# A four-layer transformer block on one core: where the attention's last product runs, how weights arrive, and how sums are parted

## The chip, the cores and the metric

One core of a Trainium2 chip runs the kernel. The metric is the device time of one execution in microseconds (us), lower is better. Five engines work side by side, each through its own list of instructions in order: PE (TensorE, the matrix products; its weight loads are shown apart as PEld), DVE (VectorE), ACT (ScalarE), POOL (GpSimd) and SP (SyncE, which here only starts DMA transfers). They meet through semaphores: an instruction that waits holds up all that is behind it in its engine's list.

## What is computed

128 sequences of 64 tokens with 128 features (`x`), one condition vector per sequence (`cond`), a context of 64 tokens per sequence (`ctx`) and a mask. Four layers follow one another, all in float32. Cut to what matters here:

```
x = layer0(x, cond, ctx)      # softmax over ctx, router over 3 experts, gate
for L in 1, 2, 3:
    x = x + [gate *] proj( attention(norm(x)) )              # self-attention, 16 heads of 8
    x = x + proj( attention(norm(x), ctx [, mask in L1]) )   # cross-attention
    x = x + [gate *] mlp( norm(x) )                          # 128 -> 512 -> 128
attention: o[q] = sum_k exp(s[q,k]) v[k] / sum_k exp(s[q,k])
```

The norms are scaled and shifted by tables made from `cond` and the weights. So there are six attentions for each sequence, named 1s, 1x, 2s, 2x, 3s, 3x (s self, x cross).

## The kernel before

**Set-up.** A first block of instructions loads all weights, in 69 DMAs: SP starts 41 for the matrices, ACT one small DMA for each of 28 bias vectors (`cols`), whose elements of 4 bytes go to one partition each. PE, DVE and ACT wait until every one has landed (`loaded`). Layer 3's weights come in as they are stored and are turned on the chip: 24 transposes on PE (L746), each copied out by DVE (L798). Beside these, small weight products are folded (L735 on PE, L776 on ACT). Then come 25 table products (PE L758, DVE L815), biases passed on, and the router's rows by sequence, which SP writes to DRAM (L724), waits for, and reads back into all partitions (L727). DVE clears buffers (`vb`, `pd`, `km`, L783 to L789) before the weights are there. A barrier of all engines ends the block.

**Main block.** The 128 sequences are cut into 32 visits (groups) of 4 sequences, 256 tokens, and five of them are under way at a time, in five sets of buffers (`NS`). A visit consists of some 260 pieces, each on one engine. The order of the pieces on each engine is not found at run time: it is written out in a table, `PLACES` (a place for each kind of piece and visit), and the PSUM banks each piece uses stand in `SPOTS`. Each engine emits its pieces in that order and waits for what they need.

The end of an attention, for each of 32 x 6 = 192, is this chain of pieces:

- `mix` (PE, L937): values and sums of the exponentials, in one product; `mixed` (ACT, L1055) copies it to `G.mixed`, two rows of 256 to a partition, where numerators and sums alternate by partition
- `part` (SP, L1063): DMAs that part the two, numerators to `G.parted[:, 0]`, sums to `G.parted[:, 1]`
- `rec` (ACT, L1069 and L1071): the reciprocal of the sums, exp(-ln)
- `oT` (DVE, L1136): numerators times reciprocals, 128 x 256, written to the buffer `qT` as well, so it shows under that name
- `p` (PE, L856 or L864): the projection

Other pieces that the text speaks of: `km` (SP, L1094) and `kp` (POOL, L1103, two instructions) build the masked keys; `ap` (POOL, L1001, two instructions) applies five of the eleven norms; `b` (POOL, L1148) adds a bias to x, 128 x 256; `spread0` (SP) writes and reads router probabilities; `pen` (DVE, L1535) makes the penalties from the mask. ACT loads another function table (L956, L1472, L1299) where its order goes from exp and ln to silu, gelu or tanh and back.

Of the kernel before, what the change touches and what calls it, by code (L numbers as in the profile page):

```python
# [13 lines left out]
S = 64  # L14
# [490 lines left out]
def build(nc, io, known):  # L505
# [3 lines left out]
    with ExitStack() as ctx:  # L509
# [71 lines left out]
        for i, w in enumerate((w1, w2, w3)):  # L581
            w["mod"] = spare[:, 6 * i:6 * i + 6, :]
# [42 lines left out]
        def vector_in(name):  # L625
            a, n = COLS[name]
            v = io[name]
            if len(v.shape) == 2:
                v = v.rearrange("e r -> (e r)")
# [1066 lines left out]
```

## Time and profile before

| | |
|---|---|
| median of 3 runs | 2492.49 us (2483.46 to 2496.09) |
| profiled execution | 2491.69 us, of which its span is 2489.9 us |
| set-up, to the first instruction of the main block | 49.8 us |
| weights landed, PE's first instruction | 30.5 us |
| PE / DVE / ACT / POOL busy over the span | 89% / 81% / 81% / 27% |
| mean granted TensorE clock | 0.985 of full speed |

The span runs from the first to the last instruction of the profiled execution. The chain that ended last is followed back from the last instruction, at each step to what released it. A busy PE is not PE at its peak, since its matmuls overlap and their ends are modelled.

### The profile page before, as it was taken

The numbers are of one execution on the slowest core, as the hardware profiler recorded it, in microseconds if no ns is written. First come the engines' busy times: TensorE is split into PE (matmuls) and PEld (weight loads), VectorE is DVE, ScalarE is ACT, GpSimd is POOL, SyncE is SP. The second block draws the span as 40 slices with busy tenths as digits, with TensorE's granted clock in tenths as the row PEclk, the third lists the DMA queues.
The fourth block names the chain that finished last, engine by engine and source line by source line (L and its number), as shares of the span: only waits on it lengthen the run. The fifth ranks groups of instructions, "written<-read, shape, count | busy, mean of one in ns | idle before, by whom it ended". The sixth has DMA issues, their size and how long they took to land.

```text
span 2489.9 us, 78678 instructions
## 1 busy us (share of the span) xinstructions
PE 2203.7 (89%) x31388; PEld 1764.1 (71%) x31388; DVE 2006.2 (81%) x4538; ACT 2004.5 (81%) x4426; POOL 683.6 (27%) x804
## 2 busy tenths in 40 slices
PE   4988898999999989999998999988989999998876
PEld 3765777777777767777776777777777777776654
DVE  5777888888888888888788888887888888888754
ACT  2887888888888878888788888887888888887864
POOL 1123322223222223322232322322322322322211
PEclk9999999999999999999999999999999999999987
DMA  5110111111111111111111111110111111110100
GB/s 132 35 40 29 42 40 39 47 34 34 49 36 42 38 41 36 34 44 42 35 45 35 45 46 34 38 42 28 44 45 36 40 42 38 33 41 28 36 27 22
DMA packets 138852, 100.62 MB, mean 40 GB/s; under 512 B 39616, under 2 KB 133760, under 8 KB 138496
## 3 DMA queue, kind: packets, MB, share of 16 engines
q1 hardware_dynamic: 129984, 95.55, 12.1%
q8 instruction: 258, 4.23, 0.7%
q10 hardware_dynamic: 8512, 0.03, 0.2%
q14 instruction: 98, 0.80, 0.1%
HBM read 28.29 MB, written 4.29 MB: 13 GB/s over the span
## 4 chain that ended last, share of the span: by engine, by line
PE 48%; ACT 27%; DMA 7%; DVE 7%; SPq 4%; issue 4%; POOL 1%; DVEq 0%; ACTq 0%; POOLq 0%
PE psum L879 10%; PE psum L921 7%; PE psum L856 7%; PE psum L906 6%; DMA wide<-wide 5%; PE psum L937 5%; ACT xn L1019 4%; SPq L1063 4%; ACT wide L1047 3%; ACT wide L1472 3%; PE psum L951 2%; PE psum L1010 2%; ACT L956 2%; ACT L1472 2%; ACT wide L1055 2%
## 5 line engine op out<-in xcount | busy, mean ns | idle before, releaser
L1103 POOL TENSOR_SCALAR km<-kT,konst 128x256 f32<-128x256 f32 x384 | 355.2, 936 | 1078.4 <-DVE kT L1083 457.2
L1047 ACT ACTIVATE wide<-psum 128x1024 f32<-128x1024 f32 x384 | 386.5, 1017 | 53.4 <-PE psum L921 51.3
L1127 DVE TENSOR_REDUCE mx<-psum 128x16 f32<-128x1024 f32 x320 | 389.1, 1216 | 47.4 <-PE psum L906 45.6
L921 PE MATMUL psum<-konst,wide 128*128 128x128 f32 x3072 | 406.1, 277 | 17.6 <-DVE wide L1129 15.3
L1129 DVE TENSOR_TENSOR wide<-psum,mx 128x1024 f32<-128x1024 f32 x320 | 391.7, 1224 | 11.0
L921 PEld LDWEIGHTS psum<-konst,wide 128*128 128x128 f32 x3072 | 351.9, 142 | 57.8 <-DVE wide L1129 26.5
L1001 POOL TENSOR_SCALAR wide<-x,mv,rstd 128x128 f32<-128x128 f32 x256 | 207.0, 815 | 587.5 <-ACT rstd L984 587.4
L1019 ACT ACTIVATE xn<-psum,table 128x64 f32<-128x64 f32 x896 | 287.0, 406 | 44.1 <-PE psum L1010 42.4
L906 PE MATMUL psum<-km,qT 32*64 32x256 f32 x6144 | 218.6, 391 | 54.9 <-DMA km<-kT 18.0
L937 PE MATMUL psum<-wide,vb 128*32 128x64 f32 x12288 | 213.6, 221 | 23.1 <-ACT wide L1047 14.0
L937 PEld LDWEIGHTS psum<-wide,vb 128*32 128x32 f32 x12288 | 183.5, 110 | 69.4 <-issue 18.6
L1156 DVE TENSOR_TENSOR x<-psum,x 128x256 f32<-128x256 f32 x320 | 133.1, 417 | 92.3 <-PE psum L871 36.6
L906 PEld LDWEIGHTS psum<-km,qT 32*64 32x64 f32 x6144 | 123.7, 132 | 102.2 <-ACT wide L1071 16.7
L956 ACT ACT_TABLE_LOAD x135 | 173.2, 1283 | 11.8 <-PEq L820 9.5
L1069 ACT ACTIVATE wide<-wide 128x256 f32<-128x256 f32 x192 | 79.7, 415 | 125.6 <-DMA wide<-wide 124.6
L1010 PE MATMUL psum<-konst,wide 128*128 128x128 f32 x704 | 146.8, 291 | 29.3 <-POOL wide L1001 10.2
L993 DVE TENSOR_SCALAR wide<-x,mv,rstd 128x128 f32<-128x128 f32 x384 | 123.5, 365 | 51.7 <-ACT rstd L984 49.5
L1472 ACT ACTIVATE wide<-psum,cols 128x256 f32<-128x256 f32 x384 | 156.5, 474 | 9.7 <-PE psum L879 7.6
L1041 ACT ACTIVATE vb<-psum 64x256 f32<-64x256 f32 x384 | 154.9, 403 | 11.1 <-PE psum L890 4.5
L973 DVE BATCH_NORM_STATS2 stats<-x 128x6 f32<-128x128 f32 x640 | 154.3, 283 | 9.0 <-PEq L820 0.9
L1136 DVE TENSOR_TENSOR qT<-wide 128x256 f32<-128x256 f32 x192 | 81.9, 429 | 90.1 <-ACT wide L1071 88.6
L1010 PEld LDWEIGHTS psum<-konst,wide 128*128 128x128 f32 x704 | 80.7, 143 | 89.2 <-issue 23.4
(223 smaller groups left out, 4537.6 us busy)
## 6 DMA issues: line engine op xcount, KB each, us to landing
wide<-wide SPq DMA_DIRECT2D x768, 64.0 KB, 1.9
wide<-probs_by_expert SPq DMA_DIRECT2D x32, 384.0 KB, 3.6
km<-kT SPq DMA_DIRECT2D x384, 32.0 KB, 1.8
x<-in_x_dram SPq DMA_DIRECT2D x32, 128.0 KB, 2.5
ctx<-in_ctx_dram SPq DMA_DIRECT2D x32, 128.0 KB, 2.3
out_dram<-x SPq DMA_DIRECT2D x32, 128.0 KB, 2.0
w0e<-in_L_xcond_e_w_dram SPq DMA_DIRECT2D x4, 384.0 KB, 5.6
mask<-in_mask_BxS_bf_dram SPq DMA_DIRECT2D x64, 8.0 KB, 3.3
```

The source lines that it names most:

```text
L879: ins = pe.matmul(b[:, n * T:(n + 1) * T], w, m, start=(i == 0), stop=(i == len(pairs) - 1))
L906: ins = pe.matmul(b[64 * b2:64 * b2 + 64, r % 2, p * 256:p * 256 + 256].rearrange("q (j k) -> q j k", j=JH), G.qT[rows, tok:tok + S], G.km ...
L921: ins = pe.transpose(b[:, p, t:t + 128], G.ss[:, 2 * c + rr, a:a + 128], ident)
L937: ins = pe.matmul(b[32 * m:32 * m + 32, a:a + S], G.vb[:, b2, p, m, odd].rearrange("k i s -> k (i s)"), G.pT[:, m // 2, p, (2 * m + odd) % ...
L956: act.add_instruction(mybir.InstLoadActFuncSet(name=nc.get_next_instruction_name(), act_func_set_id=number, ins=[], outs=[]))
L1010: ins = pe.transpose(b[:, t * 128:(t + 1) * 128], out[:, t, :], ident)
L1019: act.activation(dst[:, q * S:(q + 1) * S], tile(name)[:, q * S:(q + 1) * S], ACT.Identity, scale=table[:, scale, seq:seq + 1], bias=table ...
L1047: act.activation(G.pT[:, c].rearrange("k p h q -> k p (h q)"), two_banks(name), ACT.Exp, scale=SCALE)\
L1103: pool.tensor_scalar(G.km[:, j, :], G.kT[:], konst[:, K_OWN + j:K_OWN + j + 1], None, ALU.mult)\
L1127: dve.tensor_reduce(top, heads(s), AX_X, ALU.max).then_inc(*tick("dve", ("max", G.n, tag, c)))
L1129: dve.tensor_tensor(heads(ss), heads(s), top.unsqueeze(3).broadcast_to((128, 2, 2 * JH, S)), ALU.subtract)\
L1472: act.activation(G.hid[:, c, :], tile(name)[:, k * T:(k + 1) * T], func, bias=col(b1, c))\
```

## The change

Four things change together.

1. `oT` moves from DVE to POOL: the same `tensor_tensor` on the same operands.
2. `part` is two DMAs of 128 KB in place of four of 64 KB; the same bytes go to the same places.
3. Set-up: the weights are packed on the host, with Layer 3 already turned, all vectors in one array `columns`, and each layer's matrices side by side (`layer1`, `layer2`, `layer3`). The 24 transposes with their copies, the nine folds that were mere transposes and the condition's transpose are gone. Only ten loads are waited for at first (`loaded`); `mods` (18 blocks), `projs`, x, ctx, masks and the layers have semaphores of their own. PE waits for a layer, for x, ctx at their first use in the main block. The masks are started by ACT after its folds, `pd` and `km` are cleared by POOL. The router's rows are made first of all tables, and SP writes them to DRAM after it has started all its loads.
4. `PLACES` and `SPOTS` hold another sequence, made for these pieces (the planner's cost of `part` is 1.3 in place of 2.4, and `oT` has POOL's 0.72).

```diff
-            for s in range(2):
-                for odd in range(2):
-                    sp.dma_start(G.parted[odd:128:2, s, :], G.mixed[s:128:2, odd, :]).then_inc(parted[G.stream], 16)
+            for s in range(2):
+                sp.dma_start(G.parted[:, s, :], G.mixed[s:128:2, :, :]).then_inc(parted[G.stream], 16)
...
-            act.wait_ge(parted[G.stream], 64 * copies(G, tag))
+            act.wait_ge(parted[G.stream], 32 * copies(G, tag))
...
-        def dve_mix(dve, G, tag):
-            dve.wait_ge(parted[G.stream], 64 * copies(G, tag))
-            dve.wait_ge(*done("rec", G.n, tag))
-            dve.tensor_tensor(G.oT[:], G.parted[:, 0, :], G.parted[:, 1, :], ALU.mult).then_inc(*tick("dve", ("oT", G.n, tag)))
+        def pool_mix(pool, G, tag):
+            pool.wait_ge(parted[G.stream], 32 * copies(G, tag))
+            pool.wait_ge(*done("rec", G.n, tag))
+            pool.tensor_tensor(G.oT[:], G.parted[:, 0, :], G.parted[:, 1, :], ALU.mult).then_inc(*tick("pool", ("oT", G.n, tag)))
...
-            put(G, "part" + tag, "sp", 2.4, lambda sp: sp_part(sp, G, tag), "mixed" + tag, lag=1.7)
+            put(G, "part" + tag, "sp", 1.3, lambda sp: sp_part(sp, G, tag), "mixed" + tag, lag=1.7)
-            put(G, "oT" + tag, "dve", DVE_256, lambda dve: dve_mix(dve, G, tag), "rec" + tag)
+            put(G, "oT" + tag, "pool", POOL_ADD, lambda pool: pool_mix(pool, G, tag), "rec" + tag)
...
+        from_sp = [(fold[:, 0:n_turned, :], io["turned"]), (w0e1[:], io["experts"]), (w0g1[:], io["gate"])]
+        from_act = [(condT, io["condT"]), (cols[:], io["columns"]), (konst[:], io["consts"]), (w0r[:], io["router"]),
+                    (w0o[:], io["L0_xcond_out_w"]), (w0g2[:], io["L0_xcond_gate_w2"]),
+                    (rbias[:], io["L0_xcond_router_b"].rearrange("(o e) -> o e", o=1).broadcast_to((128, NE)))]
...
+                for dst, src in from_sp:
+                    sp.dma_start(dst, src).then_inc(loaded, 16)
+                sp.dma_start(mods, io["mods"]).then_inc(mods_in, 16)
+                sp.dma_start(projs[:], io["projs"]).then_inc(projs_in, 16)
+                for G in groups:
+                    sp.dma_start(G.x[:], token_rows(x_rows, G.n)).then_inc(x_in, 16)
+                    sp.dma_start(G.ctx[:], token_rows(c_rows, G.n)).then_inc(ctx_in, 16)
+                for L in layers:
+                    sp.dma_start(layers[L][:], io[f"layer{L}"]).then_inc(layer_in[L], 16)
                 sp.wait_ge(*done("route seq"))
                 with nc.allow_non_contiguous_dma("router rows by sequence parity"):
                     sp.dma_start(route_dram.rearrange("b p e -> p b e"), route_seq[:]).then_inc(route_out, 16)
...
+                with nc.allow_non_contiguous_dma("masks by sequence"):
+                    for G in groups:
+                        for b2 in range(2):
+                            act.dma_start(*mask_rows(G, b2)).then_inc(masks_in, 16)
+            @block.gpsimd
+            def _(pool):
+                for G in groups:
+                    pool.memset(G.km[:], 0.0)
+                    pool.memset(G.pd[:], 0.0).then_inc(*tick("pool", ("keys cleared", G.n)))
...
+        def layer_loaded(pe, G, L):
+            if G.n < NS:
+                pe.wait_ge(layer_in[L], 16)
```

## Rows read from the trace of the kernel before

**Rows 1.** The page, part 1: busy us, share of the span, instructions.

```profile
PE 2203.7 (89%) x31388; PEld 1764.1 (71%) x31388; DVE 2006.2 (81%) x4538; ACT 2004.5 (81%) x4426; POOL 683.6 (27%) x804
```

**Rows 2.** Busy by stretch: us, PE, PEld, DVE, ACT, POOL, clock, DMA, GB/s.

```profile
2.00:30.00 28.00, 0.00 (x0) 0.00 (x0) 12.30 (x25) 1.28 (x1) 0.00 (x0) 1.00 1.07 246
...
400.00:2300.00 1900.00, 1735.67 (x25167) 1396.03 (x25156) 1589.19 (x3581) 1591.34 (x3526) 548.92 (x642) 0.99 0.12 39
...
2400.00:2489.90 89.90, 62.32 (x668) 47.08 (x668) 42.44 (x92) 44.69 (x98) 12.58 (x15) 0.79 0.08 25
```

**Rows 3.** The chain that ended last: shares by engine, then by line.

```profile
PE 48%; ACT 27%; DMA 7%; DVE 7%; SPq 4%; issue 4%; POOL 1%; DVEq 0%; ACTq 0%; POOLq 0%
...
by line: PE psum L879 10.2%; PE psum L921 7.4%; PE psum L856 7.3%; PE psum L906 5.6%; DMA wide<-wide 5.4%; PE psum L937 5.2%; ACT xn L1019 4.1%; SPq L1063 4.0%; issue 3.6%; ACT wide L1047 3.5%; ACT wide L1472 2.8%; PE psum L951 2.5%; PE psu
```

**Rows 4.** Timeline, set-up: start us, us, engine, line, operation [idle before].

```profile
30.46 0.47 PE L742 MATMUL psum<-konst,x 128*128 128x128 f32 x1 [30.46 <-DMA wide<-in_L_xcond_ffn_w_dram]
...
41.86 0.58 SPq L724 DMA_DIRECT2D route_by_parity<-route_seq  x1
43.69 1.14 SPq L727 DMA_DIRECT2D route_tok<-route_by_parity  x2
...
48.33 0.56 DVE L818 COPY bias_tok<-psum 128x384 f32<-128x384 f32 x1 [0.22 <-PE psum L763]
49.79 1.28 ACT L956 ACT_TABLE_LOAD   x1 [9.48 <-PEq L820]
```

**Rows 5.** DMA queues and issues: count, KB each, median us to landing.

```profile
q10 hardware_dynamic: 8512, 0.03, 0.2%
...
wide<-wide SPq DMA_DIRECT2D x768, 64.0 KB, 1.9
...
out_dram<-x SPq DMA_DIRECT2D x32, 128.0 KB, 2.0
...
route_tok<-route_by_parity SPq DMA_DIRECT2D x2, 64.0 KB, 2.9
```

**Rows 6.** Line L770, the small vector loads from ACT during set-up.

```profile
DMA to landing us min/median/max: 2.1/5.5/7.6
```

**Rows 7.** Waits over the whole span: us in total, times, longest.

```profile
ACT wide L1069 <- DMA wide<-wide: 124.6, 89, 5.0
...
DVE qT L1136 <- ACT wide L1071: 88.6, 81, 5.9
...
PE psum L906 <- DMA km<-kT: 18.0, 10, 3.2
```

**Rows 8.** Timeline of one attention's end, from parting to projection.

```profile
1040.25 2.39 SPq L1063 DMA_DIRECT2D wide<-wide  x4
...
1043.06 3.43 SPq L1094 DMA_DIRECT2D km<-kT  x4
...
1043.96 0.42 ACT L1069 ACTIVATE wide<-wide 128x256 f32<-128x256 f32 x1 [1.05 <-DMA wide<-wide]
...
1044.93 0.42 DVE L1136 TENSOR_TENSOR qT<-wide 128x256 f32<-128x256 f32 x1 [1.57 <-ACT wide L1071]
...
1045.92 0.45 PE L856 MATMUL psum<-qT,w1proj 128*128 128x256 f32 x1
```

**Rows 9.** Lines L1136, L1148, L1103, L1001, L789: duration ns min/median/max.

```profile
L1136 DVE TENSOR_TENSOR qT<-wide x192: 403/424/660, 102.8 to 2471.9; 128x256 f32<-128x256 f32 x192
...
L1148 POOL TENSOR_TENSOR x<-x,bias_tok x96: 720/728/963, 109.2 to 2475.8; 128x256 f32<-128x256 f32 x96
...
L1103 POOL TENSOR_SCALAR km<-kT,konst x384: 909/922/1334, 83.9 to 2449.4; 128x256 f32<-128x256 f32 x192
...
L1001 POOL TENSOR_SCALAR wide<-x,mv,rstd x256: 781/793/1067, 52.0 to 2447.7; 128x128 f32<-128x128 f32 x128
...
L789 DVE MEMSET km<- x5: 912/912/912, 3.2 to 16.3; 128x1024 f32 x5
```

**Rows 10.** The page, part 5: ACT's table loads at one line.

```profile
L956 ACT ACT_TABLE_LOAD x135 | 173.2, 1283 | 11.8 <-PEq L820 9.5
```

More of the change, by code:

```diff
@@ L528, in build @@
         w0g1, w0g2, w0o = sb("w0g1", [128, 3, D]), sb("w0g2", [128, D]), sb("w0o", [128, D])
-        w1 = {n: sb("w1" + n, [128, k, D]) for n, k in (("qkv", 3), ("proj", 1), ("q", 1), ("kv", 2), ("cproj", 1), ("fc1", 4), ("fc2", 4))}
-        w2 = {n: sb("w2" + n, [128, k, D]) for n, k in (("qkv", 3), ("proj", 1), ("q", 1), ("kv", 2), ("cproj", 1), ("fc1", 4), ("fc2", 4))}
-        w3 = {n: sb("w3" + n, [128, k, D]) for n, k in (("qkv", 3), ("proj", 1), ("q", 1), ("kv", 2), ("cproj", 1), ("fc1", 4), ("fc2", 4), ("rot", 4))}
+        projs = sb("projs", [128, len(_PROJS), D])
+        layers = {L: sb(f"layer{L}", [128, sum(n for _, n in blocks), D]) for L, blocks in _LAYERS.items()}
+        weights = {}
+        for L, blocks in _LAYERS.items():
+            at = 0
+            weights[L] = {}
+            for name, n in blocks:
+                weights[L][name] = layers[L][:, at:at + n, :]
+                at += n
+        for i, (L, name) in enumerate(_PROJS):
+            weights[L][name] = projs[:, i:i + 1, :]
+        w1, w2, w3 = (weights[L] for L in (1, 2, 3))
         table = sb("table", [128, NM, B])
@@ L733, in pe_fold @@
                     pe.wait_ge(*done("folded", n - 3))
-                b = bank[4 + n % 3][:, 0:dst.shape[-1]]
-                ins = pe.transpose(b, w, ident) if rhs is None else pe.matmul(b, w, rhs, start=True, stop=True)
-                ins.then_inc(*tick("pe", ("fold product", n)))
+                pe.matmul(bank[4 + n % 3][:, 0:dst.shape[-1]], w, rhs, start=True, stop=True).then_inc(*tick("pe", ("fold product", n)))
             @block.tensor
             def _(pe):
-                pe.wait_ge(loaded, 16 * (n_sp + n_act))
-                pe.wait_ge(*done("router pad"))
-                pe.transpose(bank[7][:, 0:B], visits[NS].x[:, 0, :], ident).then_inc(*tick("pe", ("cond",)))
-                for n, (w, i) in enumerate(blocks):
+                pe.wait_ge(loaded, 16 * n_loads)
+                pe.matmul(bank[7][:, 16:20], condT, w0r[:, 2, :], start=True, stop=True).then_inc(*tick("pe", ("route product",)))
+                for n, (m, w, rhs, _, _) in enumerate(tables):
+                    if n == from_mods:
+                        pe.wait_ge(mods_in, 16)
+                        pe.wait_ge(*done("silu cond"))
                     if n >= 4:
-                        pe.wait_ge(*done("turned", n - 4))
-                    pe.transpose(bank[n % 4][:, 0:D], stage[:, n, :], ident).then_inc(*tick("pe", ("turn", n)))
+                        pe.wait_ge(*done("table", n - 4))
+                    pe.matmul(bank[n % 4][0:w.shape[-1], 0:B], w, rhs, start=True, stop=True).then_inc(*tick("pe", ("table product", n)))
                     if n < len(folds):
                         pe_fold(pe, n)
-                pe.wait_ge(*done("silu cond"))
-                pe.matmul(bank[7][:, 16:20], condT, w0r[:, 2, :], start=True, stop=True)
+                pe.wait_ge(projs_in, 16)
                 for n, (w, v, _) in enumerate(passed):
@@ L753, in _ @@
                 ins.then_inc(*tick("pe", ("passed",)))
-                pe.wait_ge(*done("turned", len(blocks) - 1))
-                for n, (m, w, rhs, _, _) in enumerate(tables):
-                    if n >= 4:
-                        pe.wait_ge(*done("table", n - 4))
-                    pe.matmul(bank[n % 4][0:w.shape[-1], 0:B], w, rhs, start=True, stop=True).then_inc(*tick("pe", ("table product", n)))
                 pe.wait_ge(*done("biases passed"))
@@ L767, in _ @@
             def _(act):
-                with nc.allow_non_contiguous_dma("per-feature vectors"):
-                    for dst, src in vectors:
+                with nc.allow_non_contiguous_dma("router bias to all rows"):
+                    for dst, src in from_act:
                         act.dma_start(dst, src).then_inc(loaded, 16)
-                act.wait_ge(*done("condT"))
+                act.wait_ge(loaded, 16 * n_loads)
                 act.activation(silT, condT, ACT.Silu).then_inc(*tick("act", ("silu cond",)))
-                act.wait_ge(*done("silu cond"))
                 for n, (w, rhs, dst, bias) in enumerate(folds):
@@ L787, in _ @@
                         dve.memset(G.vb[rows].rearrange("k b p m o i s -> k (b p m o) i s")[:, :, own, 1], 1.0)
-                    dve.memset(G.pd[:], 0.0)
-                    dve.memset(G.km[:], 0.0)
-                dve.memset(w0r[:, :, 3:4], 0.0).then_inc(*tick("dve", ("router pad",)))
-                dve.wait_ge(loaded, 16 * (n_sp + n_act))
-                dve.wait_ge(*done("cond"))
-                dve.tensor_copy(condT, bank[7][:, 0:B]).then_inc(*tick("dve", ("condT",)))
-                dve.wait_ge(*done("condT"))
-                dve.tensor_scalar(col("L0_xcond_gate_b2"), col("L0_xcond_gate_b2"), 0.5, None, ALU.mult)
-                for n, (w, i) in enumerate(blocks):
-                    dve.wait_ge(*done("turn", n))
-                    dve.tensor_copy(w3[w][:, i, :], bank[n % 4][:, 0:D]).then_inc(*tick("dve", ("turned", n)))
-                dve.wait_ge(*done("turned", len(blocks) - 1))
-                half = HD // 2
-                for n, (w, i) in enumerate(rot_of):
-                    src = w3[w][:, i, :].rearrange("p (h t d) -> p h t d", h=RG, t=2)
-                    dst = w3["rot"][:, n, :].rearrange("p (h t d) -> p h t d", h=RG, t=2)
-                    dve.tensor_scalar(dst[:, :, 0, :], src[:, :, 1, :], -1.0, None, ALU.mult)
-                    dve.tensor_copy(dst[:, :, 1, :], src[:, :, 0, :])
-                dve.wait_ge(*done("passed"))
-                for n, (_, _, b) in enumerate(passed):
-                    ins = dve.tensor_tensor(b, b, bank[7][:, 2 * n:2 * n + 1], ALU.add)
-                ins.then_inc(*tick("dve", ("biases passed",)))
+                dve.wait_ge(loaded, 16 * n_loads)
+                dve.tensor_scalar(col("L0_xcond_gate_b2"), col("L0_xcond_gate_b2"), 0.5, None, ALU.mult)
+                dve.wait_ge(*done("route product"))
                 dve.tensor_copy(route_seq[:, NE:4], bank[7][:, 16 + NE:20])
@@ L816, in _ @@
                         .then_inc(*tick("dve", ("table", n)))
+                dve.wait_ge(*done("passed"))
+                for n, (_, _, b) in enumerate(passed):
+                    ins = dve.tensor_tensor(b, b, bank[7][:, 2 * n:2 * n + 1], ALU.add)
+                ins.then_inc(*tick("dve", ("biases passed",)))
                 dve.wait_ge(*done("bias rows"))
@@ L1340, in put, with put_product @@
                                 [(full(t), n) for t, n in takes], [full(t) for t in gives], table, lag))
-        def put_product(G, name, tile_name, cost, mats, *after, wait=()):
+        def layer_loaded(pe, G, L):
+            if G.n < NS:
+                pe.wait_ge(layer_in[L], 16)
+        def put_product(G, name, tile_name, cost, mats, *after, wait=(), layer=None):
             def emit(pe):
+                if layer is not None:
+                    layer_loaded(pe, G, layer)
                 for w in wait:
@@ L1387, in queries @@
             if L < 3:
-                put_product(G, "q" + tag, (tag, "q"), PE_MM, [(wq, G.xn[:])], before, wait=[ready])
+                put_product(G, "q" + tag, (tag, "q"), PE_MM, [(wq, G.xn[:])], before, wait=[ready], layer=L)
                 put(G, "qT" + tag, "act", ACT_BIAS, lambda act: act_out(act, G, (tag, "q"), G.qT[:], bq, ("qT", G.n, tag)),
@@ L1399, in keys @@
             if L < 3:
-                put_product(G, "k" + tag, (tag, "k"), PE_MM, [(wk, src[:])], *before, wait=[ready])
+                put_product(G, "k" + tag, (tag, "k"), PE_MM, [(wk, src[:])], *before, wait=[ready], layer=L)
             else:
@@ L1645, with packed @@
     "L3_xcond_q_w", "L3_xcond_k_w", "L3_xcond_v_w", "L3_xcond_ca_out_w", "L3_xcond_ffn_w1", "L3_xcond_ffn_w2"]
+_LAYERS = {1: [("qkv", 3), ("q", 1), ("kv", 2), ("fc1", 4), ("fc2", 4)],
+           2: [("qkv", 3), ("q", 1), ("kv", 2), ("fc1", 4), ("fc2", 4)],
+           3: [("qkv", 3), ("proj", 1), ("q", 1), ("kv", 2), ("cproj", 1), ("fc1", 4), ("fc2", 4), ("rot", 4)]}
+_PROJS = [(1, "proj"), (2, "proj"), (1, "cproj"), (2, "cproj")]
+def packed(arrays):
+    p = "L0_xcond_"
+    w = {n: arrays[n] for n in arrays}
+    chunks = lambda a: a.reshape(-1, 128, a.shape[-1]).transpose(1, 0, 2)
+    halves = lambda a: a.reshape(128, -1, 128)
+    whole = lambda *parts: np.ascontiguousarray(np.concatenate(parts, axis=1))
+    out = {"x": w["x"], "ctx_1024": w["ctx_1024"], "mask_BxS2_bf0": w["mask_BxS2_bf0"], "consts": w["consts"]}
+    for n in ("router_b", "out_w", "gate_w2"):
+        out[p + n] = w[p + n]
+    out["condT"] = np.ascontiguousarray(w["cond_1024"].T)
+    out["columns"] = whole(*[w[n].reshape(-1, 128).T for n in COLS])
+    out["turned"] = whole(*[w[p + n].T[:, None] for n in ("Wq", "Wk", "Wv")],
+                          *[w[p + "e_w2"][e, c * 128:c * 128 + 128].T[:, None] for e in range(NE) for c in range(2)])
+    out["experts"] = np.ascontiguousarray(w[p + "e_w1"].reshape(NE, 3, 128, 2 * D).transpose(2, 0, 1, 3))
+    out["gate"] = whole(chunks(w[p + "gate_w1"]))
+    out["router"] = np.ascontiguousarray(np.pad(chunks(w[p + "router_W"]), ((0, 0), (0, 0), (0, 1))))
+    out["mods"] = whole(halves(w["L1_xcond_ada_w"]), halves(w["L2_xcond_W_mod"]), *[halves(w[f"L3_xcond_ln{i}_w"].T) for i in (1, 2, 3)])
+    out["projs"] = whole(*[halves(w[n]) for n in ("L1_xcond_sa_proj_w", "L2_xcond_W_proj", "L1_xcond_ca_proj_w", "L2_xcond_W_cproj")])
+    for L, names in ((1, ("ada", "qkv_w", "q_w", "kv_w", "fc1_w", "fc2_w")), (2, ("W_mod", "W_qkv", "W_qc", "W_kvc", "W_mlp1", "W_mlp2"))):
+        parts = [w[f"L{L}_xcond_{n}"] for n in names[1:]]
+        out[f"layer{L}"] = whole(*[halves(a) for a in parts[:-1]], chunks(parts[-1]))
+    l3 = {n: w[f"L3_xcond_{n}"].T for n in ("qkv_w", "sa_out_w", "q_w", "k_w", "v_w", "ca_out_w", "ffn_w1", "ffn_w2")}
+    swap = np.arange(128).reshape(RG, 2, 16)[:, ::-1].reshape(-1)
+    turned = [l3["qkv_w"][:, 0:128], l3["qkv_w"][:, 128:256], l3["q_w"], l3["k_w"]]
+    out["layer3"] = whole(*[halves(l3[n]) for n in ("qkv_w", "sa_out_w", "q_w", "k_w", "v_w", "ca_out_w", "ffn_w1")],
+                          chunks(l3["ffn_w2"]), *[a[:, swap][:, None] for a in turned])
+    return out
@@ L1685 @@
         arrays[n] = np.ascontiguousarray(a)
+    arrays = packed(arrays)
     found = {}
```

103 lines of the change are left out of this document (27 added, 76 removed), and 717 rows, old and new, of tables (PLACES, SPOTS, turned).

## The prediction

> **What bounds the kernel now.** I read the page's busy shares first [rows 1]: PE 89%, DVE and ACT 81% each, POOL 27%. No engine is the bound alone; three in-order engines hold each other up. The stretches [rows 2] split the span in three. In set-up, to 30 us, PE does nothing: it waits for loads that move 246 GB/s. In the steady stretch from 400 to 2300 us PE is busy 1736 of 1900 us (91%), DVE and ACT 84% each, so 164 us of PE's time are all that better order can win there. In the last 90 us PE is busy 69%, at a mean granted clock of 0.79. Then the chain that ended last [rows 3]: PE 48%, ACT 27%, and from the attention's end the landing of partings (5.4%, 134 us) and their issue by SP (4.0%, 100 us). At 1.9 us a landing [rows 5] that is some 70 of the 192 partings. Last the waits [rows 7]: ACT stands 124.6 us at the parted sums, 89 times; DVE 88.6 us at the reciprocal behind it. One instance shows the cost [rows 8]: four issues take 2.39 us, ACT idles 1.05 us, DVE 1.57 us, and PE's projection comes 5.7 us after the first issue.
>
> **Set-up.** The main block starts at 49.8 us [rows 4]. Of this, 30.5 us is loading, then 18.4 us work to the end of the copy at 48.89 (48.33 + 0.56), then 0.9 us barrier. The router rows are read back by 43.69 + 1.14 + 2.9 = 47.7 [rows 4, 5], close behind.
>
> After the change the first ten loads hold 2.34 MB (blocks of 65,536 bytes: 9 turned, 18 experts, 3 gate; 0.37 MB from ACT). At 246 GB/s from 2 us [rows 2] they land at about 11.5 us. Of the 18.4 us of work, PE's transposes (30.46 to 39.9, 9.4 us) go; some 9 us of tables and copies stay, the 13 folds beside them: compute is done at about 21 to 23 us. ACT then starts ten mask DMAs, of 0.6 us each. DVE has less to clear. POOL's: a memset of 1024 columns lies between DVE's 0.91 us and four times POOL's 256-column instruction, 3.7 us [rows 9]; with `pd`, five turns are 6 to 23 us. I take the slow end, and all of it hides behind what follows; without that cover it would end at about 24 us, still below it.
>
> That cover is SP. It starts all its loads, 7.86 MB (120 blocks), before the router's write. If the write goes behind them, it starts when 8.23 MB have moved: 33.5 us at 246 GB/s, less 5 us for the 8512 packets of four bytes that are gone (0.2% of 2490 us [rows 5]), plus 2: 30.5. It lands 1.8 us later (41.86 to 43.69 [rows 4]), the read takes 1.14 + 2.9, the barrier 0.9: the main block starts at 37.2, a gain of 12.6. If it need not queue, ACT's masks set the end, about 26 us: a gain of 24. If packed rows move no faster and the route still waits longest, 5 is the low end. I take 12.6, by the vector loads: they are of 0.5 to 3 KB, yet landed after 5.5 us in the median and 7.6 at most, against 2.1 at best [rows 6]; a small transfer does wait here. The Trainium skill (DMA: Bandwidth & Descriptors, Queues, rings and completion order) says that on each DMA engine descriptors of one ring are consumed in ring order, which is the 12.6; without that rule the sum would be 11 us lower. The trace agrees only so far as these latencies go.
>
> The new waits at first use cost nothing: x, ctx and the layers lie ahead of the router's write in SP's queue, so they are there before the main block. DVE's wait for the masks sits third in its list, with all of DVE behind it; issued by 27 us, landed by some 31, it is over by then.
>
> **The attention's end, 192 times.** SP: four issues at 0.6 us (2.39 [rows 8]) become two, -1.2 us if a 128 KB issue costs as one does now, 0 if it costs two. Landing: 1.9 us at 64 KB, 2.0 at 128 KB [rows 5]: +0.1. `oT`: POOL's only `tensor_tensor`, of the same shape, takes 0.728 us, DVE's 0.424 [rows 9]: +0.3. Net -0.8 us, between -1.2 and +0.4. Over the 70 partings on the chain that is -56 us, ends -84 and +28. It can't all arrive: the chain passes on to PE and ACT, which are over 80% full. By the places in the diff, steady visits have 3.0 PE pieces between `part` and `rec`, where before there were 3.8: the new sequence spends most of the saved time at once. I take a third, -19.
>
> Queued behind `part` on SP is often `km` (in [rows 8] its issue follows 0.4 us after); PE waited 18 us for such copies [rows 7]. They come 1.2 us earlier; this is within the ends above.
>
> **DVE and POOL.** DVE loses 192 x 0.424 = 81 us of work and the 88.6 us in which it stood at the reciprocal [rows 7]. By DVE's 7% of the chain [rows 3] that is 170 x 0.07 = 12; half of it I counted with the partings: -6. Ends 0 and -35. POOL gains 140 us: 27% becomes 33%. POOL now stands and waits at the reciprocal, with a `kp` pair (101 of 191 places) or an `ap` pair (42) next behind it; their users are covered by POOL's idle 67%, and by 18.7 PE pieces between `kp` and scores in the mean. If that cover fails, see the slower rival.
>
> ACT's order has 275 changes of function table in place of 271: 4 x 1.283 = 5 us [rows 10], at ACT's 27% of the chain: +1.4. The tail repeats the same pattern with fewer visits; by the places its shape is unchanged, and I give it nothing of its own.
>
> **The sum.** The profiled execution took 2491.7 (median 2492.5): 2491.7 - 12.6 - 19 - 6 + 1.4 = 2455.5, so 2455.
>
> **The rivals.**
> - *The partings give most of what the chain shows.* -56 from them, -24 in set-up: 2491.7 - 80 + 1 = 2413; with the whole -35 of DVE, 2378. For it: ACT stood 89 times. Against: the shorter distance in places.
> - *The sequence gives nothing.* A 128 KB issue costs two, or the chain just passes to PE: 2491.7 - 12.6 = 2479.
> - *Nothing at all.* Loads packed otherwise move no faster, the route's round trip ends at 45 us, and the sequence gives nothing: 2487. This is also the case in which the change doesn't do what it says.
> - *POOL is late: slower.* The plan costs an `ap` pair at 0.9 and a `kp` pair at 1.4 us; the rows give 1.59 and 1.84 [rows 9]. An `oT` that comes up behind one is late by up to that pair. In the diff 136 of 192 `oT` follow such a pair, and in steady visits 36 of 138 have at most one PE piece between `oT` and `p` to cover it, 50 of 192. At a whole pair each: 50 x 1.75 = 87 us; with half, 44, and set-up's gain: 2491.7 - 12.6 + 44 = 2523. It decides once over 8 of these come a whole pair late beyond what the sequence wins. For it: POOL's list can't be passed. Against: POOL idles three quarters of the time, and the median cover is 5 PE pieces, where DVE's `oT` had 3.
> - *A lock between DVE and POOL.* The rows show POOL's `tensor_tensor` at 963 ns and its copies at 1334 against medians of 728 and 922 [rows 9], so some are held up by 0.24 to 0.41 us. On the 50 uncovered that is at most 20 us, which would eat the -19: 2475. The Trainium skill (SBUF — State Buffer, Who interferes with whom) says that a DVE instruction with two SBUF inputs and a GpSimd one that reads SBUF exclude each other for a whole instruction, which speaks against this move; but the moved product was itself such an instruction on DVE, and the trace shows the medians close to the minima.
>
> **How the numbers follow.** Forecast, 2425 to 2470: 0.50. Partings give most, below 2425: 0.18. Sequence gives nothing or the lock eats it, 2470 to 2480: 0.14. Nothing at all, 2480 to 2504: 0.10. POOL late, above 2504: 0.08. For eight in ten I leave out the slower rival and the upper half of "nothing", and the lower half of the large gain: 2412 to 2486. A measurement of this kernel can tell about 0.5% from no change, 12.5 us: faster is below 2480, 0.82; within it 0.10; slower 0.08.
>
> **What would show each step.** First instruction of the main block near 37 us, and SP's router write landing at about 32; near 26 it didn't queue. Two issues a parting of about 1.2 us in sum, landing near 2.0; ACT's wait at L1069 under 124.6. `oT` on POOL at 0.73 us; DVE busy near 1925 us, POOL near 820. PE's idle in the steady stretch below 164 of 1900. Wrong would be: PE waiting for POOL at the projection by more than some 30 us in all, or ACT's wait at the parted sums as large as before.

## The result, and the profile after

The kernel after the change takes 2376.02 us in the median of 4 runs (2374.70 to 2385.36), the one before, run beside it, 2494.29 us: a ratio of 0.9542 (95% interval 0.9504 to 0.9580). The change wins 118 us, where 37 were forecast. The profiled execution of after took 2375.34 us.

The page of after, part 1 (busy us, share of the span, instructions; to be read against [rows 1]), and part 4, the chain that ended last, shares by engine [rows 3]:

```profile
PE 2194.4 (92%) x31356; PEld 1748.5 (74%) x31356; DVE 1941.4 (82%) x4304; ACT 1996.9 (84%) x4419; POOL 841.1 (35%) x1006
...
PE 50%; ACT 26%; DVE 17%; issue 3%; DMA 1%; POOL 1%; SPq 0%; DVEq 0%; ACTq 0%; POOLq 0%
```

The busy time of PE and ACT is within half a per cent of what it was; the same work lies in a shorter span. From the chain the partings are gone: transfers fell from 7% to 1%, SP's issue from 4% to 0. DVE took their place (7% to 17%).

The stretches [rows 2], columns as there:

```profile
2.00:30.00 28.00, 14.11 (x92) 13.33 (x92) 15.40 (x47) 5.41 (x15) 4.51 (x8) 0.99 0.84 299
2.00:25.40 23.40, 11.40 (x72) 10.89 (x73) 13.01 (x37) 5.41 (x15) 4.51 (x8) 1.00 0.96 350
400.00:2300.00 1900.00, 1796.01 (x26109) 1433.67 (x26108) 1602.62 (x3525) 1652.74 (x3670) 696.73 (x825) 1.00 0.13 40
```

PE works in set-up now, and in the steady stretch it idles 104 of 1900 us, where it idled 164. Sixty of 1900 us, over the whole main block, is the larger part of the gain.

The waits [rows 7]: us in total, times, longest. L1017 is the reciprocal on ACT, L1084 the product `oT`, L805 and L813 the projections.

```profile
POOL qT L1084 <- ACT wide L1019: 610.8, 140, 18.3
...
ACT wide L1017 <- DMA wide<-wide: 36.5, 32, 3.2
```

and who waited for `oT`, in PE's weight loads and in PE itself:

```profile
  PEld psum L805: 13.1, 18
  PEld psum L813: 13.1, 22
  PE psum L805: 5.8, 9
  PE psum L813: 5.8, 8
```

ACT's stand (its time of waiting) at the parted sums fell from 124.6 to 36.5 us, 89 times to 32. DVE no longer stands at the reciprocal; POOL does, for 611 us, and almost nobody waits for it.

Durations (ns min/median/max) of `oT` on POOL and of the two parting issues on SP [rows 8, 9], and the landing of these:

```profile
L1084 POOL TENSOR_TENSOR qT<-wide x192: 717/742/1752, 85.0 to 2355.8; 128x256 f32<-128x256 f32 x192
...
L1011 SPq DMA_DIRECT2D wide<-wide x384: 527/599/1586, 81.0 to 2352.2; - x192
...
DMA to landing us min/median/max: 2.0/2.1/3.9
```

An issue of 128 KB costs the 0.6 us that one of 64 KB cost: two take 1.20 us where four took 2.39.

The timeline of set-up [rows 4]:

```profile
14.00 0.59 PE L699 MATMUL psum<-w0r,qT 128*128 128x4 f32 x2 [14.00 <-DMA rbias<-in_L_xcond_router_b_dram]
...
15.45 0.63 SPq L684 DMA_DIRECT2D route_by_parity<-route_seq  x1
...
23.37 6.61 ACTq L733 DMA_DIRECT2D mask<-in_mask_BxS_bf_dram  x10
25.70 1.28 SPq L687 DMA_DIRECT2D route_tok<-route_by_parity  x2
28.59 0.56 DVE L765 COPY bias_tok<-psum 128x384 f32<-128x384 f32 x1 [1.03 <-PE psum L716]
31.31 1.28 ACT L905 ACT_TABLE_LOAD   x1 [7.68 <-PEq L767]
```

The main block starts at 31.31 us where it started at 49.79. Three things end within a microsecond or so: the last copy (29.15), ACT's mask issues (29.98) and the router's reads (the second is issued at 26.2 and lands 3.2 us after that, at 29.4).

### The profile page after: what moved, and what is told of

Its sections match the earlier page's. It is cut to its first block, busy times and chain, and to the rows that moved or that the text cites. A ratio compares the mean times of both kernels' runs of the same rounds, so it can differ in the third digit from the quotient of the medians.

```text
span 2373.6 us, 78154 instructions
## 1 busy us (share of the span) xinstructions
PE 2194.4 (92%) x31356; PEld 1748.5 (74%) x31356; DVE 1941.4 (82%) x4304; ACT 1996.9 (84%) x4419; POOL 841.1 (35%) x1006
## 4 chain that ended last, share of the span: by engine, by line
PE 50%; ACT 26%; DVE 17%; issue 3%; DMA 1%; POOL 1%; SPq 0%; DVEq 0%; ACTq 0%; POOLq 0%
PE psum L828 11%; PE psum L805 8%; PE psum L870 7%; PE psum L855 6%; PE psum L886 5%; DVE mx L1075 4%; ACT wide L996 4%; ACT xn L968 4%; DVE wide L1077 4%; ACT wide L1429 3%; PE psum L900 3%; PE psum L839 3%; ACT L1429 2%; ACT L905 2%; PE psum L959 2%
## 5 line engine op out<-in xcount | busy, mean ns | idle before, releaser
L1075 DVE TENSOR_REDUCE mx<-psum 128x16 f32<-128x1024 f32 x320 | 388.9, 1215 | 45.0 <-PE psum L855 43.4
L870 PE MATMUL psum<-konst,wide 128*128 128x128 f32 x3072 | 399.5, 275 | 17.6 <-DVE wide L1077 14.4
L870 PEld LDWEIGHTS psum<-konst,wide 128*128 128x128 f32 x3072 | 346.1, 141 | 63.2 <-DVE wide L1077 31.3
L1084 POOL TENSOR_TENSOR qT<-wide 128x256 f32<-128x256 f32 x192 | 152.2, 794 | 644.9 <-ACT wide L1019 610.8
L828 PE MATMUL psum<-xn,layer 128*128 128x256 f32 x1152 | 300.1, 394 | 20.2 <-ACT xn L968 17.0
L968 ACT ACTIVATE xn<-psum,table 128x64 f32<-128x64 f32 x896 | 287.6, 407 | 21.6 <-PE psum L959 19.3
L828 PEld LDWEIGHTS psum<-xn,layer 128*128 128x128 f32 x1152 | 207.2, 193 | 70.8 <-ACT xn L968 30.5
L855 PE MATMUL psum<-km,qT 32*64 32x256 f32 x6144 | 217.1, 388 | 22.5 <-ACT rstd L931 2.6
L855 PEld LDWEIGHTS psum<-km,qT 32*64 32x64 f32 x6144 | 122.2, 131 | 69.2 <-ACT wide L1429 8.5
L959 PE MATMUL psum<-konst,wide 128*128 128x128 f32 x704 | 143.3, 288 | 27.8 <-DVE wide L942 9.1
```

What stands on the lines that cost most here:

```text
L828: ins = pe.matmul(b[:, n * T:(n + 1) * T], w, m, start=(i == 0), stop=(i == len(pairs) - 1))
L855: ins = pe.matmul(b[64 * b2:64 * b2 + 64, r % 2, p * 256:p * 256 + 256].rearrange("q (j k) -> q j k", j=JH), G.qT[rows, tok:tok + S], G.km ...
L870: ins = pe.transpose(b[:, p, t:t + 128], G.ss[:, 2 * c + rr, a:a + 128], ident)
L968: act.activation(dst[:, q * S:(q + 1) * S], tile(name)[:, q * S:(q + 1) * S], ACT.Identity, scale=table[:, scale, seq:seq + 1], bias=table ...
L1075: dve.tensor_reduce(top, heads(s), AX_X, ALU.max).then_inc(*tick("dve", ("max", G.n, tag, c)))
```

## The experiments

### The parts, alone and together

All kernels here have the new set-up. The main block varies in three ways: the sequence (`PLACES`, `SPOTS`) of before or of after, `oT` on VectorE or GpSimd, four parting DMAs or two. Three theories were to be told apart: the operations give the gain in any order; the sequence gives it; neither does without the other.

The set-up alone: the kernel after with `PLACES` and `SPOTS` of the kernel before, and these two edits (the counts that ACT and `oT` wait for go back to 64 with the first):

```diff
-                sp.dma_start(G.parted[:, s, :], G.mixed[s:128:2, :, :]).then_inc(parted[G.stream], 16)
+                for odd in range(2):
+                    sp.dma_start(G.parted[odd:128:2, s, :], G.mixed[s:128:2, odd, :]).then_inc(parted[G.stream], 16)
...
-            put(G, "oT" + tag, "pool", POOL_ADD, lambda pool: pool_mix(pool, G, tag), "rec" + tag)
+            put(G, "oT" + tag, "dve", DVE_256, lambda dve: dve_mix(dve, G, tag), "rec" + tag)
```

> The new set-up alone: weights packed and waited for at first use, but the old sequence, the product on DVE and four parting DMAs. In the two profiles the main block starts 18.5 us earlier after the change (49.79 to 31.31). If set-up passes through to the end unchanged: 2494.3 - 18.5 = 2476. If some of the 118 us comes from the steady stretch running better because of the set-up (weights laid out otherwise in SBUF, other buffers): below 2465. If the late part of the loads or the masks now stand in the main block's way: above 2480. ACT's wait at the parted sums should stay near the 124.6 us of before.

Measured: 2479.73 us, ratio 0.9948 (0.9930 to 0.9966). The main block starts at 30.66 us here, 19.1 earlier than before, and some 15 us of these reach the end; ACT's stand at the parted sums is 125.0 us, as before.

Both operations in the old sequence: the old `PLACES` and `SPOTS` alone, without the two edits of the diff.

> New set-up, two parting DMAs and the product on GpSimd, but the old sequence. Theory 1 (the operations do it: the halved issue and the moved product take the stalls at the reciprocal out of ACT's and DVE's lists, whatever the order): 2400 to 2415, ACT's wait at the parted sums below 60 us. Theory 2 (the new order of pieces does it): 2465 to 2476, hardly better than the new set-up alone. Theory 3 (the operations are worth something only in an order that is made for them): 2440 to 2465, with PE waiting at the projection for GpSimd, whose late products the old order doesn't foresee.

Measured: 2506.88 us, ratio 1.0056 (1.0038 to 1.0074), slower than before. The third theory had the mechanism of the moved product, as the waits below show, but not the size. The other two are refuted as they stand; the runs with two DMAs alone show further down that the first holds for the parting.

The new sequence alone: the two edits of the diff, in the new `PLACES` and `SPOTS`.

> New set-up and the new sequence, but four parting DMAs and the product on DVE. Theory 1 (operations): 2475 to 2500, ACT's wait at the parted sums as large as the 124.6 us of before or larger, since the new order leaves only 3.0 PE pieces between parting and reciprocal where the old left 3.8. Theory 2 (sequence): 2390 to 2405. Theory 3 (both together): 2440 to 2475.

Measured: 2697.12 us, ratio 1.0817 (1.0795 to 1.0839), 217 us slower than with the old sequence. None of the theories had that.

After, with four DMAs:

> The kernel after the change with one part undone: four parting DMAs of 64 KB in place of two of 128 KB. If the halved issue is what frees ACT at the reciprocal, ACT's wait there goes from 36.5 us back to 100 or more and the time to 2420 to 2450 (1.2 us later for each parting on the path). If the moved product and the order carry the gain, 2376 to 2390.

Measured: 2451.12 us, ratio 0.9824 (0.9800 to 0.9848), with ACT's stand at 107.9 us: the halved parting is worth 75 us here.

The old sequence with two DMAs, `oT` on VectorE:

> New set-up, old sequence, product on VectorE as before; two parting DMAs instead of four is the one edit against the run of the set-up alone (2479.7 us). If the shorter parting is worth in any order what it is in the new one (2451.1 to 2376.0 with the product on GpSimd, 75 us): about 2405. If it is worth the third that the prediction took: 2461. If the chain only passes on to PE and ACT: 2475 to 2480. ACT's wait at the parted sums should fall from 125.0 us to about 44, the value of the old sequence with two DMAs and the product on GpSimd, whatever the time does.

Measured: 2385.77 us, ratio 0.9576 (0.9531 to 0.9620). This one edit brings the old kernel with its new set-up to within 10 us of the kernel after. Its steady stretch, and its stand at the sums:

```profile
400.00:2300.00 1900.00, 1775.54 (x26071) 1431.39 (x26059) 1637.37 (x3675) 1643.43 (x3648) 568.82 (x664) 1.00 0.13 40
```

```profile
ACT wide L1017 <- DMA wide<-wide: 51.1, 37, 3.1
```

and its chain by engine, from which the partings are gone as from that of after:

```profile
PE 57%; ACT 27%; DVE 9%; issue 3%; DMA 2%; SPq 0%; POOL 0%; DVEq 0%; ACTq 0%; POOLq 0%
```

The old sequence with `oT` on GpSimd, four DMAs:

> New set-up, old sequence, four parting DMAs; the product on GpSimd instead of VectorE is the one edit against the set-up alone (2479.7 us). If what made the old sequence with both edits slower (2506.9 us) is GpSimd's late product, it stands here without the shorter parting to cover it: 2530 to 2590, with PE's wait for the product above the 54 us that PE had there. If moving the product is free and the two DMAs are what the old order can't use: 2470 to 2485. If it relieves VectorE as the prediction has it: 2445 to 2474.

Measured: 2584.95 us, ratio 1.0374 (1.0333 to 1.0415): 105 us slower for the moved product. PE itself stands 62.4 us for it.

After, with `oT` on VectorE:

> The kernel after the change with one part undone: the product on VectorE, where the new sequence has it on GpSimd. With four DMAs that cost 246 us (2451.1 to 2697.1). If VectorE's standing at the reciprocal is the cause, two DMAs bring the reciprocal some 0.8 us earlier, and its stand falls from 223 us to 120 to 160: 2530 to 2600. If it is VectorE's extra work in a sequence that has no room for it, two DMAs give the same 75 us as on GpSimd: about 2622.

Measured: 2626.86 us, ratio 1.0545 (1.0502 to 1.0588). Two DMAs give 70 us, which is the second reading's number; DVE still stands 185.9 us at the reciprocal, where the first expected 120 to 160. The second reading's reason is not confirmed by that: the run with VectorE's extra work alone, further down, puts this work at 33 us.

All eight, with the new set-up, median us:

| sequence | `oT` on | four DMAs | two DMAs | two for four |
|---|---|---|---|---|
| of before | VectorE | 2479.7 | 2385.8 | -94 |
| of before | GpSimd | 2585.0 | 2506.9 | -78 |
| of after | VectorE | 2697.1 | 2626.9 | -70 |
| of after | GpSimd | 2451.1 | 2376.0 | -75 |

Read by column pairs, the parting is worth 70 to 94 us whatever lies around it. Read by rows, the sequence and the engine of `oT` are one part: either alone costs 105 to 241 us, the two together win 29 with four DMAs and 10 with two. For the 10 a second pair speaks, further down (2382.0 against 2377.3): that is at the edge of what can be told.

Why the moved product costs so much in the old sequence is seen in who waits for it. Old sequence, both operations (`oT` is L1084):

```profile
  PEld psum L813: 45.5, 39
  PE psum L813: 33.4, 26
  PEld psum L805: 29.7, 22
  PE psum L805: 20.8, 12
```

PE itself stands 54 us for GpSimd's product, where it stands 9.0 for VectorE's in the same order (two DMAs, 2385.8 us) and 11.6 for GpSimd's in the kernel after. ACT's stand at the normed rows is 98.5 us (27.0 and 19.3 in these two), DVE's at the scores 85.0 (35.7 and 43.4): both wait for PE, whose projections come late. By the places, visits 5 to 27 have 3.4 PE pieces between `oT` and the projection in the old order, 5.0 in the new one. And why the new sequence can't have the product on VectorE is seen in DVE's list, four DMAs (`oT` is L1085 there):

```profile
DVE qT L1085 <- ACT wide L1020: 223.1, 96, 9.4
...
PE psum L870 <- DVE wide L1078: 74.7, 36, 7.8
```

The new order has `oT` 1.1 DVE pieces behind the reciprocal in the mean of the same visits, the old one 2.3. On GpSimd, which has little else, an early place costs next to nothing (PE's 11.6 us); on DVE all that is behind it stands as well, the scores less their maxima (L1078), for which PE waits, among it.

Waiting is not the whole cost of these pairs; part of it is PE's own speed. The mean granted clock was 0.950 and 0.958 of full speed in the two runs with the new order and `oT` on VectorE, 0.954 and 0.969 in the two with the old order and `oT` on GpSimd, and 0.982 to 0.992 in the other four; PE's busy time was 2287, 2265, 2250 and 2218 us against 2177 to 2212 for the same instructions. One stretch shows it, new order, two DMAs, `oT` on VectorE: from 536 to 540 us the granted clock is 0.50, the lower of the two levels (1.2 in place of 2.4 GHz), after PE stood 5.87 us, and the same eight products take 1.94 us in place of 1.04:

```profile
530.57 1.04 PE L870 MATMUL psum<-konst,wide 128*128 128x128 f32 x8
537.47 1.94 PE L870 MATMUL psum<-konst,wide 128*128 128x128 f32 x8 [5.87 <-DVE wide L1077]
```

```profile
532.00:536.00 4.00, 0.00 (x0) 0.00 (x0) 1.49 (x2) 2.34 (x4) 0.00 (x0) 0.82 0.00 0
536.00:540.00 4.00, 2.53 (x10) 2.44 (x11) 2.32 (x7) 0.55 (x1) 0.00 (x0) 0.50 0.00 0
```

### Work or waiting on VectorE

```diff
+        def dve_extra(dve, G, tag):
+            if extras:
+                dve.wait_ge(*done(*extras[-1]))
+            extras.append(("extra", G.n, tag))
+            dve.tensor_tensor(idle_out[:], w0e1[:, 0, 0, :], w0e1[:, 0, 1, :], ALU.mult).then_inc(*tick("dve", extras[-1]))
...
+            put(G, "extra" + tag, "dve", DVE_256, lambda dve: dve_extra(dve, G, tag), "rec" + tag)
```

> The kernel after the change, and besides VectorE makes a product of the same shape and type from two constant SBUF tiles into a tile that nobody reads, 192 times, at the places in its list where the moved product would stand, waiting for nothing. So VectorE has the moved product's work again (some 81 us), but not its wait for the reciprocal. If the wait in VectorE's list is what the move took away: 2376 to 2400. If the work is: near the time of the same sequence with the product on VectorE (2550 to 2620). In between, the part of each is read off.

Measured: 2409.25 us, ratio 0.9668 (0.9630 to 0.9705). The work costs 33 us of the 251 between this sequence with `oT` on DVE (2626.9) and on GpSimd (2376.0); the other 218 are the wait at that place in DVE's list and what follows from it; of these, 65 us are PE's longer busy time (2264.9 against 2199.4 us, at a mean granted clock of 0.958 against 0.991). The 33 are near what DVE's share gives: 80 us of work at the 31% that DVE has of this run's chain are 25. Durations (ns min/median/max) of the added product and of POOL's:

```profile
L1094 DVE TENSOR_TENSOR idle_out<-w0e x192: 391/416/980, 83.8 to 2387.5; 128x256 f32<-128x256 f32 x192
...
L1087 POOL TENSOR_TENSOR qT<-wide x192: 717/742/1772, 83.9 to 2389.2; 128x256 f32<-128x256 f32 x192
```

Both of these read two operands from SBUF, on DVE and on POOL, 192 times each. The medians stay at 416 and 742 ns, that of POOL as in the kernel after. Single ones take up to 980 and 1772 ns, but POOL's longest was 1752 already without the added product. The Trainium skill (SBUF — State Buffer, Who interferes with whom) has such a pair exclude each other for a whole instruction. The medians show no cost of it at these places; what single late ones add is within the 33 us.

### What of the parting counts: its end, or SP's list behind it

```diff
             for s in range(2):
                 sp.dma_start(G.parted[:, s, :], G.mixed[s:128:2, :, :]).then_inc(parted[G.stream], 16)
+            if issued:
+                sp.wait_ge(extra_in, 32 * len(issued))
+            issued.append(tag)
+            for half in range(2):
+                sp.dma_start(idle_out[half:128:2, :], w0e1[half:128:2, 0, 0, :]).then_inc(extra_in, 16)
```

> New set-up, old sequence, product on VectorE, two parting DMAs (2385.8 us), and behind them on SP two more DMAs of 64 KB from a constant tile into a tile that nobody reads, waited for by nobody but SP's next such pair. So SP issues four DMAs at each attention's end again, as in the run of the set-up alone (2479.7 us), but the reciprocal waits for the first two only. If the 94 us come from the parting that ends 1.2 us earlier for ACT: 2385 to 2392. If they come from SP's list, which is free 1.2 us earlier for the copies of the masked keys (PE stood 15.1 us for these at the scores with four DMAs, and for none of note with two): 2400 to 2480; by those 15 us alone, 2401.

Measured: 2423.07 us, ratio 0.9719 (0.9685 to 0.9752), between the two. ACT stands 50.9 us at the sums, as with two DMAs; PE stands for the copies of the masked keys again (L858 is the scores; the second line is the same wait at L855 with two DMAs and nothing behind them, 2385.8 us; us, times, longest):

```profile
PE psum L858 <- DMA km<-kT: 22.8, 15, 3.1
```

```profile
PE psum L855 <- DMA km<-kT: 1.9, 2, 1.4
```

So of the 94 us, 57 (2479.7 to 2423.1) come from partings that end 1.2 us earlier for ACT, and 37 (2423.1 to 2385.8) from SP's list, in which the next copies wait 1.2 us less. Of the 57, 20 show as less busy time of PE (2201.2 to 2181.6 us), at a mean granted clock of 0.989 in place of 0.982. PE's own wait for the key copies accounts for 21 of the 37; DVE's wait for the scores rises with it, from 35.7 to 59.0 us, and in the chain that ended last the key copies' landings hold 33.7 us with the idle copies and 4.8 without. The idle copies also move bytes (51 GB/s in the steady stretch in place of 40), but the key copies land in 1.8 us in the median of either kernel, which speaks for the place in the list and not the transfer.

### The sums first

```diff
-            for s in range(2):
-                sp.dma_start(G.parted[:, s, :], G.mixed[s:128:2, :, :]).then_inc(parted[G.stream], 16)
+            for s in (1, 0):
+                sp.dma_start(G.parted[:, s, :], G.mixed[s:128:2, :, :]).then_inc((parted if s == 0 else summed)[G.stream], 16)
...
-            act.wait_ge(parted[G.stream], 32 * copies(G, tag))
+            act.wait_ge(summed[G.stream], 16 * copies(G, tag))
...
```

`oT` still needs both: its own wait is for the DMA with the numerators (16 in place of 32), besides that for the reciprocal.

> New set-up, old sequence, two parting DMAs, product on VectorE (2385.8 us), with one edit: of the two DMAs the one with the sums is issued first and has a semaphore of its own, and ACT's reciprocal waits for that one alone. The sums land some 0.6 us earlier for ACT, the second issue no longer lies before them. If each tenth of a microsecond ahead of the reciprocal is worth what the step from four to two DMAs was (94 us for 1.2 us): 47 us, 2339. If ACT's stand is what is to be had (51.1 us at 37 reciprocals): at most 37 x 0.6 = 22 us, 2364. If the chain lies on PE by now: 2378 to 2386, with ACT's wait at the sums near 30 us all the same.

Measured: 2382.03 us, ratio 0.9567 (0.9540 to 0.9594).

> The kernel after the change, with the sums issued first and waited for alone, as in the run beside it. ACT stood 36.5 us at 32 reciprocals: at most 32 x 0.6 = 19 us, 2357, if it all arrives; 2370 to 2378 if PE, which is busy 92% of the span, takes its place.

Measured: 2377.28 us, ratio 0.9548 (0.9526 to 0.9570). ACT's stand at the sums halves in both (51.1 to 28.5 us, 36.5 to 17.7), the time doesn't follow: 4 us at most. With the partings off the chain, what they still hold up is not what ends last. This also shows where the gain of 1.2 us ended: the next 0.6 us is worth next to nothing. No version here beats the kernel after.

### The router's write

```diff
-                for L in layers:
-                    sp.dma_start(layers[L][:], io[f"layer{L}"]).then_inc(layer_in[L], 16)
                 sp.wait_ge(*done("route seq"))
...
+                for L in layers:
+                    sp.dma_start(layers[L][:], io[f"layer{L}"]).then_inc(layer_in[L], 16)
```

The router's write and its two reads stand between the two places. In the same kernel the masks' ten issues move ahead of ACT's folds, the small router loads to the front of ACT's list, and the constants (`konst`) to the end of its loads.

> The kernel after the change with its set-up in another order: SP starts the three layers' loads (3.1 MB) after the router's write and reads, ACT starts the small router loads first and the masks before its folds. If the router's write waits behind loads of its own queue, it lands 18 to 20 us into the run, not at 25.7, and the main block starts at 25 to 28 us in place of 31.3: 2370 to 2374. If its 10 us have another cause (its small packets, DRAM), it lands at 25 again and the main block starts at 30 to 32 as before: 2376. If the layers now come too late for the first visit: above 2378, with PE waiting for a layer's load.

Measured: 2376.74 us, ratio 0.9545 (0.9521 to 0.9569). The router's write (issued at 15.45 and at 16.42 us), landing in the kernel after and in this one:

```profile
DMA to landing us min/median/max: 10.2/10.2/10.2
```

```profile
DMA to landing us min/median/max: 3.7/3.7/3.7
```

and the end of set-up in this one, by the timeline:

```profile
29.45 0.56 DVE L765 COPY bias_tok<-psum 128x384 f32<-128x384 f32 x1 [1.03 <-PE psum L716]
30.91 1.28 ACT L905 ACT_TABLE_LOAD   x1 [6.43 <-PEq L767]
```

A write of 2 KB lands after 10.2 us behind 3.1 MB that its own queue has yet to move, and after 3.7 without them. The main block starts only 0.4 us earlier, because the work of PE and DVE ends at 30.0 us by itself: of the three ends that lay together in the kernel after, two were moved and the third holds. It even comes 0.9 us later than there, since PE waits until 15.54 us for `konst`, which lands last now, and began at 14.00 in the kernel after; so this run doesn't show all that the earlier write could give. No wait for a layer's load appears.

## Why the prediction was wrong

The direction was right, and so was the mechanism of the partings; their size was not, and this one step made most of the difference. With the 94 us of the run that halves them alone, in place of the 19, the sum would have come to 2380.5.

- **The partings: the step that failed.** The full reading was 70 partings on the chain times 0.8 us, 56; then "it can't all arrive" and "the new sequence spends most of the saved time at once", by 3.8 and 3.0 PE pieces between `part` and `rec` (visits 5 to 27 have 3.9 and 3.2): "I take a third, -19". Measured, the halved parting is worth 70 to 94 us in any of the four surroundings, and 57 of these are its earlier end, the full reading to a microsecond. That hit is partly luck: the 0.8 had POOL's slower `oT` taken off, which the run doesn't have; at 1.1 us the reading gives 77. And 20 of the 57 are PE's busy time at a higher granted clock, which the reading doesn't know. The cut had no ground. The distance was counted in pieces of PE, but who stands at the sums is ACT, and between `mixed` and `rec` ACT has some 5 pieces of its own in either order (5.1 and 5.2). And a chain that passes to engines over 80% full doesn't return the gain by that alone: PE was busy 91% of the steady stretch [rows 2], and 94.5% after.
- **The key copies, priced at nothing.** The prediction saw `km` queued behind `part` on SP and PE's 18.0 us of waiting for it [rows 7], and put it "within the ends above". It is a term of its own, 37 us. The chain of before showed little of it: SP's 4.0%, 100 us [rows 3], all stand right before the partings' own landings, and the key copies hold 25 us, 19 of landing and 6 of issue. What the rows did show is a list on SP in which `km` comes next.
- **The sequence, priced as a loss of distance.** Here the sign was wrong: with `oT` on GpSimd the new sequence wins 131 to 134 us over the old one (2585.0 to 2451.1, 2506.9 to 2376.0). It pays for the moved product, which alone costs 105 to 121, and leaves 10. The prediction's -6 for DVE, ends 0 and -35, stands where this pair belongs, and the 10 lies within; that is luck, for it was reckoned as a relief of DVE, and in the old order the move is a loss.
- **Set-up.** The prediction has 12.6 us; the main block starts 18.5 us earlier (19.1 in the run of the set-up alone, where 15 reach the end). The order in the queue was right, as the write's 10.2 us and the 3.7 of the run without the layers ahead show; the last layer landed at 25.4 and the write at 25.7. The Trainium skill (DMA: Bandwidth & Descriptors, Queues, rings and completion order), which the forecast leaned on, agrees with that. Mis-sized was the rate: 246 GB/s was taken, less 5 us, which comes to some 290; the loads moved 350 until 25.4 us (the 299 up to 30 us contain the idle end), so the write landed at 25.7 and not at 32.3. The read was counted half a microsecond too long, since a landing runs from the start of its issue. The compute that was to end at 21 to 23 us ended at 29.2: PE began at 14.0, not at 11.5, and the work took 15.2 us where the 9 or so that were left of the old 18.4 were counted. So the write was forecast 7 us too late and the compute at least 6 too early.
- **POOL's memset.** 0.95 us, next to DVE's 0.91; the slow end of 3.7 was taken. It lay behind loads at either price.
- **Right.** Issue 1.20 us, landing 2.1 (forecast 2.0), `oT` 0.742 us on POOL, DVE busy 1941 and POOL 841 (1925 and 820). ACT loads tables 277 times in place of 275, where four more were counted.
- **The rivals.** "The partings give most", 2413, and 2378 with DVE's whole share, came closest, and the 2378 got there by other terms: 56 + 24 + 35 against 94 + 15 + 10. "POOL is late" is real in the old sequence and larger than its 44 to 87 us: 105 to 121. (By the places, 59 of 192 have at most one PE piece of cover in the new order, not 50.) In the new one PE stands 11.6 us for it, below the 30 that were to refute the forecast.

The account by runs: 2494.8 before, -15 for set-up, -57 for partings that end earlier, -37 for SP's list, -10 for product and sequence together: 2376. The last is near the limit of what can be told; the split of the 94 goes by one run, whose idle copies are not free of traffic of their own.

What stays open is how much an order made for two DMAs and `oT` on VectorE would give; there was none to run.

## What to carry to other kernels

Where issues of a queue stand in the chain beside their landings, count both ends of a saved issue: the transfer that ends earlier, and the next one in that list; and before a gain is cut down because it "can't all arrive", name the wait that takes its place. An order written out by hand and the engine of a piece are one part: a piece that waits is cheap on an engine with little else and costs what stands behind it on a full one, so neither can be priced, or tried, without the other. After a gain try the next step of the same kind: here 1.2 us of parting gave 94 us and the next 0.6 us at most 4. And compare PE's busy time and granted clock between versions before a difference is put down to waiting alone.

## What the runs showed of the hardware

An issue on SP of 128 KB took as long as one of 64 KB, 0.60 us, and landed 0.2 us later in the median (2.1 against 1.9). In set-up SP was held up in issuing itself: the fifth of its loads of x and ctx took 3.90 us to issue where the four before it took 0.5 each, with 3.8 MB started ahead of it on SP's queue (4.97 us at the same place in the run with the router's write ahead of the layers):

```profile
4.78 0.51 SPq L679 DMA_DIRECT2D ctx<-in_ctx_dram  x1
5.33 3.90 SPq L678 DMA_DIRECT2D x<-in_x_dram  x1
```

So what is put behind the bulk loads waits twice: the router's row was ready at 14.85 us, SP's list came to its write at 15.45, and the queue took until 25.7. PE's clock fell to its lower level behind an idle of 5.87 us in the stretch shown above, and the same products took 1.94 us in place of 1.04.
